# A causal mask applied by a VectorE multiply after the exponential, in place of a TensorE matmul before it

## The chip, the cores and the metric

The kernel runs on the 8 cores of one Trainium2 chip, two sequences per core, with no exchange between cores. The metric is the device time of the slowest core in microseconds. Each core has TensorE (PE in the rows, with its weight loads as PEld), VectorE (DVE), ScalarE (ACT), GpSimd (POOL) and SyncE (SP, which issues DMAs). Every engine works through its own list of instructions in the order in which the program wrote them, and waits on semaphores of the others.

## The reference

One transformer layer on 16 sequences of 2048 tokens with width 1024, 16 heads of 64:

```python
Q, K, V = x @ Wq.T, x @ Wk.T, x @ Wv.T          # split in 16 heads, rotary on Q and K
logits = einsum('bhnd,bhmd->bhnm', Q, K) / sqrt(64)
logits = where(causal, logits, -inf)
attn   = softmax(logits) @ V                    # then @ Wo.T
x = layernorm(x + attn)
h = gelu(x @ binarize(w1).T + b1)               # 4096 wide, weights mean(|w|) * sign(w)
x = layernorm(x + h @ binarize(w2).T + b2)
```

Only the line with `where(causal, ...)` is done in another way by the change.

## The kernel before

Each core does, for each of its two sequences, the projections with rotary (tiles of 128 tokens) and then attention. After both sequences it binarizes the two feed-forward weights, and then runs the feed-forward part in 8 blocks of 512 tokens.

**Attention.** The queries are cut in four blocks of 512, `Ts` = 0 to 3. In each block a loop runs over 8 pairs of heads, `hp` = 0 to 7, and in each pair a loop runs over steps `k`, one for each 128 keys: 4, 8, 12 and 16 steps in the four blocks. In a step TensorE computes the scores of both heads, keys on partitions and queries on columns, into two of three PSUM slots of psA (line 593); ScalarE takes the exponential with a bound as bias, into a bf16 tile of probabilities in SBUF (tile RB, line 616); and TensorE multiplies the values by the probabilities of the *previous* step into psE or psB (line 563). A column of ones in the values makes the 65th row of the result the sum of the probabilities. So the order on TensorE within step k is: scores of k, then probabilities times values of k-1.

**The mask.** The last four steps of each pair are on the diagonal. In step j of these four the scores are computed only for columns from 128*j on (512, 384, 256 and 128 columns), and the first 128 of these columns hold the triangle. Before, the mask is a second matmul into the same scores: the identity times a 128x128 tile `maskt` of zeros and -1e30 (line 604), two in each diagonal step, 512 in all. In block 0 all four steps of a pair are diagonal.

**The normalization of a pair** runs late, in the middle of the next pair. A list `queue` holds closures with a due number; at the top of each step at most two that are due are taken out. At step 0 of the next pair come ScalarE's Ln and Exp of the sums (lines 636 and 642), and at step 3 comes `norm_tail`: two VectorE operations that split the reciprocals in a high and a low bf16 part (lines 658 and 661), four TensorE matmuls that spread them over 64 partitions (line 669), a VectorE copy (line 680) and two VectorE products (lines 686 and 695). This is written into the program ahead of that step's scores, probabilities and everything else. At the end of a block eight more closures follow, the output projection, the residual and the layer norm (lines 482 to 528); they are taken out from step 3 of the first pair of the next block on.

Which engine waits for whom is written by hand: each operation gives the tokens that it waits for, and a wait holds back all that stands behind it on the same engine.

Of the kernel before, what the change touches and what calls it, by code (L numbers as in the profile page):

```python
# [10 lines left out]
ALU = mybir.AluOpType  # L11
AX = mybir.AxisListType

LN_EPS = 1e-5
NEG_BIG = -1.0e30


def cfg_full():
# [65 lines left out]
def build_program(cfg):  # L84
# [36 lines left out]
    ident = A("ident", [128, 128], BF16).ap()  # L121
    maskt = A("maskt", [128, 128], BF16).ap()
# [71 lines left out]
    kb = KB(nc)  # L194
    T, V, Sc, Sy, G = "tensor", "vector", "scalar", "sync", "gpsimd"

    def program():
# [21 lines left out]
        for s in range(NSEQ):  # L219
# [324 lines left out]
            for Ts in range(NSUPQ):  # L544
# [3 lines left out]
                for hp in range(NPAIR):  # L548
# [25 lines left out]
                    for k in range(nk):  # L574
                        sa = scnt[0] % 3
                        sb = (scnt[0] + 1) % 3
                        scnt[0] += 2
                        kstep[0] += 2
                        for _ in range(2):
                            if queue and queue[0][0] <= kstep[0]:  # L580
                                queue.pop(0)[1]()
                            else:
                                break
                        band_j = k - Ts * QS
                        coff = max(0, band_j) * 128
                        stmm = {}
                        for eh, sl in ((0, sa), (1, sb)):
                            ww = [psA_user.get(sl)]
                            if Ts == 0 and hp == 0 and k == 0 and eh == 0:
                                ww += p1_end + [m13]  # L590
                            stmm[eh] = kb.op(
                                T, lambda e, k=k, hp=hp, e64=eh * 64, sl=sl,
                                coff=coff, qw=qw: e.matmul(  # L593
                                    psA[:, sl * 512 + coff:sl * 512 + qw],
                                    k_fm[e64:e64 + 64,
                                         hp * S + k * 128:hp * S + (k + 1) * 128],
                                    q_fm[e64:e64 + 64,
                                         hp * S + q0 + coff:hp * S + q0 + qw],
                                    start=True, stop=(band_j < 0)),
                                waits=ww)  # L600
                        if band_j >= 0:
                            for eh, sl in ((0, sa), (1, sb)):
                                stmm[eh] = kb.op(
                                    T, lambda e, sl=sl, coff=coff: e.matmul(  # L604
                                        psA[:, sl * 512 + coff:
                                            sl * 512 + coff + 128],
                                        ident, maskt, start=False, stop=True),
                                    waits=[t_maskt] if (Ts == 0 and hp == 0
                                                        and eh == 0) else ())
                        if k > 0:  # L610
                            emit_pv(0, k - 1, prev_ex[0])
                            emit_pv(1, k - 1, prev_ex[1])
                        for eh, sl in ((0, sa), (1, sb)):
                            hh = 2 * hp + eh
                            ex = kb.op(Sc, lambda e, sl=sl, eh=eh, coff=coff,
                                       k=k, hh=hh, qw=qw: e.activation(  # L616
                                           pt_sb2[k % 2][:, eh * 512 + coff:
                                                          eh * 512 + qw],
                                           psA[:, sl * 512 + coff:sl * 512 + qw],
                                           AF.Exp,  # L620
                                           bias=mbb2[:, Ts * H + hh:
                                                     Ts * H + hh + 1],
                                           scale=SCALE),
                                       waits=[stmm[eh],
                                              pt_user.get((k % 2, eh))])
                            psA_user[sl] = ex
                            prev_ex[eh] = ex
                    pvm0 = emit_pv(0, nk - 1, prev_ex[0])
                    pvm1 = emit_pv(1, nk - 1, prev_ex[1])
                    if True:  # L630
# [390 lines left out]
def host_prep(cfg, n_cores, L0_attn_x, L0_attn_Wq, L0_attn_Wk, L0_attn_Wv,  # L1021
              L0_attn_Wo, L0_ffn_w1, L0_ffn_b1, L0_ffn_w2, L0_ffn_b2):
    NSEQ, S, D, H, DK, FF = (cfg[k] for k in ("NSEQ", "S", "D", "H", "DK", "FF"))
    NFC = FF // 128
    x = np.ascontiguousarray(np.asarray(L0_attn_x, dtype=np.float32))
    Wq = np.asarray(L0_attn_Wq, np.float32)
    Wk = np.asarray(L0_attn_Wk, np.float32)
    Wv = np.asarray(L0_attn_Wv, np.float32)
    Wo = np.asarray(L0_attn_Wo, np.float32)
    w1 = np.ascontiguousarray(np.asarray(L0_ffn_w1, np.float32))  # L1030
    w2 = np.ascontiguousarray(np.asarray(L0_ffn_w2, np.float32))
    b1 = np.asarray(L0_ffn_b1, np.float32)
    b2 = np.asarray(L0_ffn_b2, np.float32)

    perm = np.concatenate([np.concatenate([h * DK + np.arange(0, DK, 2),
                                           h * DK + np.arange(1, DK, 2)])
                           for h in range(H)])
    shared = dict(
        wqT=np.ascontiguousarray(Wq[perm].T),
        wkT=np.ascontiguousarray(Wk[perm].T),  # L1040
        wvT=np.ascontiguousarray(Wv.T),
        woT=np.ascontiguousarray(Wo.T),
        w1=w1, w2=w2,
        b1r=np.ascontiguousarray(b1.reshape(NFC, 128).T),
        b2b=np.ascontiguousarray(np.broadcast_to(b2, (128, D))),
        identd=np.eye(128, dtype=ml_dtypes.bfloat16),
        epsd=np.full((128, 1), LN_EPS, dtype=np.float32),
        tinyd=np.full((128, 1), 1e-30, dtype=np.float32),
        onesd=np.ones((1, 128), dtype=ml_dtypes.bfloat16),
        masktd=np.where(np.arange(128)[:, None] <= np.arange(128)[None, :],  # L1050
                        0.0, NEG_BIG).astype(ml_dtypes.bfloat16),
    )
    pos = np.arange(S, dtype=np.float64)
    inv = cfg["THETA"] ** (-np.arange(0, DK, 2, dtype=np.float64) / DK)
    ang = pos[:, None] * inv[None, :]
    shared["roped"] = np.ascontiguousarray(
        np.concatenate([np.cos(ang), np.sin(ang)], axis=1).astype(ml_dtypes.bfloat16))
    B = x.shape[0]
    per = B // n_cores
    assert per == NSEQ  # L1060
    return [dict(shared, xs=np.ascontiguousarray(x[c * per:(c + 1) * per]))
            for c in range(n_cores)]
# [10 lines left out]
```

How the kernel before makes its waits and increments, by code:

```python
    def _waits(self, waits):  # L48
        for tok in waits:
            if tok is None:
                continue
            if isinstance(tok, (list, tuple)) and tok and \
                    isinstance(tok[0], (list, tuple)):
                self._waits(tok)
                continue
            sem_name, val = tok
            if val > self.last_wait[sem_name]:
                self.eng[self.cur].wait_ge(self.sems[sem_name], val)
                self.last_wait[sem_name] = val
# [1 line left out]
    def op(self, engname, emit, waits=()):  # L61
        sem = {"tensor": "ct", "vector": "cv", "scalar": "cs",
               "gpsimd": "cg"}[engname]
        self.n[sem] += 1
        tok = (sem, self.n[sem])
        if self.cur == engname:
            self._waits(waits)
            emit(self.eng[engname]).then_inc(self.sems[sem], 1)
        return tok
# [1 line left out]
    def dma(self, engname, sem, out, in_, waits=()):  # L71
        self.n[sem] += 16
        tok = (sem, self.n[sem])
        if self.cur == engname:
            self._waits(waits)
            self.eng[engname].dma_start(out=out, in_=in_).then_inc(self.sems[sem], 16)
        return tok
```

## Time and profile before

| what | value |
|---|---|
| three runs, slowest core | 3623.43, 3627.91 and 3683.11 us; median 3627.91 us |
| the profiled execution: span of its slowest core (core 3) | 3622.0 us, 1.4 us under the fastest of the runs and 5.9 us under their median |
| all cores of it | 3604.8 to 3622.0 us, mean granted clock 0.782 to 0.788 |
| busy share of the span | PE 70%, DVE 28%, ACT 41%, POOL 6% |
| instructions on PE, DVE, ACT | 11026, 1392, 2338 |
| attention of the first sequence | about 306 to 1118 us of the span |

What the profiled execution took outside its span is not shown on its own, so its whole time is known only as 3622.0 us and a little more. The busy shares are means over stages with different limits, so what follows reads the attention stage by itself. In a timeline the bracket at the end of a row holds the idle time of that engine just ahead of the row and what ended it; "x2" means that two equal instructions were merged, with the time from the start of the first to the end of the last.

### The profile page before, as it was taken

To read this page: it belongs to the slowest core of one execution; us is meant where nothing else is said; L and a number is where in the kernel's file an instruction comes from. 1 tells how busy PE (TensorE), PEld (TensorE's weight loads), DVE (VectorE), ACT (ScalarE), POOL (GpSimd) and SP (SyncE) were. 2 spreads that over 40 slices of the span, in tenths; PEclk is the share of its full clock that TensorE was granted. 3 is DMA by queue.
4 is the path that set the end of the run, shared out by engine and by line. 5 is a ranking of instruction groups with operands and counts; after the bars stand their busy time and mean duration, and the time that the engine had idled before them with its cause. 6 is when DMAs were issued, how large, how long until landed. Compare 5 with 4: busy or idle time off the path is not lost.

```text
span 3622.0 us, 33689 instructions; the slowest of 8 cores (3604.8 to 3622.0 us)
## 1 busy us (share of the span) xinstructions
PE 2531.8 (70%) x11026; PEld 1018.7 (28%) x11026; DVE 1007.3 (28%) x1392; ACT 1502.6 (41%) x2338; POOL 233.0 (6%) x375
## 2 busy tenths in 40 slices
PE   2996575777866977576858843119797797887976
PEld 1442121222213432121212212114343343433432
DVE  0664323222124653323131136210202202112022
ACT  0555273755842545363738826233213122122130
POOL 0000000000000000000000001111120110201101
PEclk9995666777877985667778765559898898998988
DMA  7100101000011110101010025343321322323212
GB/s 131 42 24 4 44 10 45 7 21 31 3 32 64 36 47 12 43 11 42 4 43 9 4 83 186 110 123 104 128 93 71 122 100 103 95 94 137 86 55 93
DMA packets 68825, 225.35 MB, mean 62 GB/s; under 512 B 12210, under 2 KB 16306, under 8 KB 67634
## 3 DMA queue, kind: packets, MB, share of 16 engines
q0 software_dynamic: 32960, 117.46, 11.0%
q1 hardware_dynamic: 35698, 105.74, 8.3%
q8 instruction: 95, 1.56, 0.2%
q14 instruction: 72, 0.59, 0.1%
HBM read 185.42 MB, written 41.94 MB: 63 GB/s over the span
## 4 chain that ended last, share of the span: by engine, by line
PE 53%; DVE 16%; ACT 12%; issue 10%; DMA 7%; another core or an unknown queue 1%; DVEq 1%; SPq 0%; POOL 0%; ACTq 0%; POOLq 0%
PE psA L593 7%; PE psB L896 6%; PE psA L928 6%; PE psE L896 6%; PE psB L563 5%; PE psE L563 5%; DMA RS<-xs 4%; PE psA L482 4%; PE psE L928 3%; PE psB L928 3%; ACT RB L616 3%; ACT RS L636 2%; DMA RW<-w 2%; ACT RB L327 2%; PE psA L604 2%
## 5 line engine op out<-in xcount | busy, mean ns | idle before, releaser
L616 ACT ACTIVATE RB<-psA,kn 128x512 bf16<-128x512 f32 (+3 forms) x1280 | 711.5, 626 | 296.9 <-PE psA L593 198.5
L593 PE MATMUL psA<-RQ 64*128 64x512 bf16 (+3 forms) x1280 | 371.7, 438 | 206.5 <-ACT RB L616 196.5
L482 PE MATMUL psA<-RW,RB 128*128 128x512 bf16 x512 | 186.7, 530 | 235.1 <-DVE RS L494 195.3
L896 PE MATMUL psB<-RW,RQ 128*128 128x512 bf16 x1024 | 266.2, 407 | 119.7 <-ACT RW L903 108.8
L947 DVE TENSOR_TENSOR RS<-psA,b2s 128x1024 f32<-128x1024 f32 x16 | 18.8, 1219 | 920.4 <-PE psE L928 920.4
L928 PE MATMUL psA<-RW 128*128 128x512 bf16 x1024 | 262.8, 379 | 7.4 <-ACT RW L903 7.4
L269 PE MATMUL psA<-RW,RB 128*128 128x512 bf16 x1024 | 230.6, 384 | 42.1 <-DMA RW<-woT 28.8
L563 PE MATMUL psE<-RB,RQ 128*65 128x512 bf16 (+3 forms) x640 | 241.0, 457 | 16.9 <-ACT RB L616 15.3
L896 PE MATMUL psE<-RW,RQ 128*128 128x512 bf16 x1024 | 250.1, 388 | 0.0
L563 PE MATMUL psB<-RB,RQ 128*65 128x512 bf16 (+3 forms) x640 | 239.9, 454 | 9.7 <-ACT RB L616 8.0
L593 PEld LDWEIGHTS psA<-RQ 64*128 64x128 bf16 x1280 | 88.3, 97 | 554.1 <-issue 540.3
L869 ACT CAST RW<-psA 128x1024 bf16<-128x1024 f32 x32 | 32.4, 1012 | 444.0 <-PE psA L864 444.0
L658 DVE CAST RS<-RS 1x1024 bf16<-1x1024 f32 x64 | 43.6, 681 | 607.8 <-ACT RS L642 607.8
L76 POOL DMA_DIRECT2D RW<-bw2s x256 | 137.5, 538 | 990.3 <-PE psA L928 966.4
L896 PEld LDWEIGHTS psB<-RW,RQ 128*128 128x128 bf16 x1024 | 103.9, 103 | 256.7 <-issue 150.3
L519 ACT ACTIVATE stat<-stat,epsb 128x1 f32<-128x1 f32 x32 | 9.4, 295 | 385.7 <-DVE RS L514 385.7
L482 PEld LDWEIGHTS psA<-RW,RB 128*128 128x128 bf16 x512 | 58.7, 123 | 359.8 <-issue 343.1
L928 PE MATMUL psE<-RW 128*128 128x512 bf16 x512 | 152.3, 379 | 0.0
L928 PE MATMUL psB<-RW 128*128 128x512 bf16 x512 | 152.3, 379 | 0.0
L903 ACT ACTIVATE RW<-psB,b1s 128x512 bf16<-128x512 f32 x128 | 88.0, 687 | 141.5 <-PE psB L896 136.1
L269 PEld LDWEIGHTS psA<-RW,RB 128*128 128x128 bf16 x1024 | 98.9, 99 | 163.7 <-issue 52.7
L798 PE MATMUL psB<-ident,RB 128*128 128x128 bf16 x128 | 16.2, 307 | 179.3 <-DVE RB L790 144.1
(142 smaller groups left out, 2902.2 us busy)
## 6 DMA issues: line engine op xcount, KB each, us to landing
RW<-bw2s POOLq DMA_DIRECT2D x256, 256.0 KB, 2.8
RS<-xs SPq DMA_DIRECT2D x64, 512.0 KB, 3.8
x2s<-RS SPq DMA_DIRECT2D x32, 512.0 KB, 2.9
RW<-w POOLq DMA_DIRECT2D x32, 512.0 KB, 4.9
RW<-w POOLq DMA_DIRECT2D x8, 2048.0 KB, 9.6
RS<-x2s SPq DMA_DIRECT2D x16, 512.0 KB, 5.8
bw2s<-RB POOLq DMA_DIRECT2D x32, 256.0 KB, 3.5
RW<-x2s SPq DMA_DIRECT2D x16, 512.0 KB, 7.3
```

What stands on the lines that cost most here:

```text
L76: self.eng[engname].dma_start(out=out, in_=in_).then_inc(self.sems[sem], 16)
L269: return e.matmul(pdst[:, half * 512:(half + 1) * 512], x_fm[:, dc * 128:(dc + 1) * 128], wb[:, dc * 1024 + half * 512: dc * 1024 + (half ...
L327: sq = kb.op(Sc, lambda e, ro=ro: e.activation(tmpX, ro, AF.Square, bias=mxc[:, 3:4]), waits=[pv.get(("tmpX_r",)), t_mxz])
L482: bank=bank: e.matmul(bank, attn_sup[:, hp * 512 + j * 128: hp * 512 + (j + 1) * 128], wo_b[:, hp * 1024 + piece * 512: hp * 1024 + (piece ...
L563: pvps=pvps: e.matmul(pvps[0:65, eh * 512 + coff:eh * 512 + qw], v_tm4[:, k, hh, :], pt_sb2[k % 2][:, eh * 512 + coff: eh * 512 + qw], sta ...
L593: coff=coff, qw=qw: e.matmul(psA[:, sl * 512 + coff:sl * 512 + qw], k_fm[e64:e64 + 64, hp * S + k * 128:hp * S + (k + 1) * 128], q_fm[e64: ...
L604: T, lambda e, sl=sl, coff=coff: e.matmul(psA[:, sl * 512 + coff: sl * 512 + coff + 128], ident, maskt, start=False, stop=True),
L616: k=k, hh=hh, qw=qw: e.activation(pt_sb2[k % 2][:, eh * 512 + coff: eh * 512 + qw], psA[:, sl * 512 + coff:sl * 512 + qw], AF.Exp, bias=mb ...
L636: pvps=pvps, qw=qw: e.activation(lrv, pvps[64:65, e2 * 512:e2 * 512 + qw], AF.Ln, scale=2.0 ** 40, bias=tinyb[0:1, :]),
L896: e.matmul(ps[:, q0:q1], bw1T[:, dc * FF + fc * 128: dc * FF + (fc + 1) * 128], x2_fm[:, dc * SUP + q0:dc * SUP + q1], start=(dc == 0), st ...
L903: ge[fc] = kb.op(Sc, lambda e, fc=fc, ps=ps: e.activation(h_fm[:, fc * SUP:(fc + 1) * SUP], ps[:, 0:SUP], AF.Gelu, bias=b1s[:, fc:fc + 1], ...
L928: f2 = kb.op(T, lambda e, c=c, j=j, half=half: e.matmul(tile_ps[j][:, half * 512:(half + 1) * 512], h_fm[:, c * SUP + j * 128:c * SUP + (j ...
```

## The change

The mask tile becomes ones and zeros in place of zeros and -1e30. The 512 mask matmuls go. After the two exponentials of a diagonal step, two VectorE products multiply the 128 triangle columns of each head's probabilities by the mask tile, in place, and what TensorE waits for before it uses these probabilities is the product in place of the exponential.

```diff
                                     q_fm[e64:e64 + 64,
                                          hp * S + q0 + coff:hp * S + q0 + qw],
-                                    start=True, stop=(band_j < 0)),
+                                    start=True, stop=True),
                                 waits=ww)
-                        if band_j >= 0:
-                            for eh, sl in ((0, sa), (1, sb)):
-                                stmm[eh] = kb.op(
-                                    T, lambda e, sl=sl, coff=coff: e.matmul(
-                                        psA[:, sl * 512 + coff:
-                                            sl * 512 + coff + 128],
-                                        ident, maskt, start=False, stop=True),
-                                    waits=[t_maskt] if (Ts == 0 and hp == 0
-                                                        and eh == 0) else ())
                         if k > 0:
                             emit_pv(0, k - 1, prev_ex[0])
                             emit_pv(1, k - 1, prev_ex[1])
...
                             psA_user[sl] = ex
                             prev_ex[eh] = ex
+                        if band_j >= 0:
+                            for eh in range(2):
+                                blk = pt_sb2[k % 2][:, eh * 512 + coff:
+                                                    eh * 512 + coff + 128]
+                                prev_ex[eh] = kb.op(
+                                    V, lambda e, blk=blk: e.tensor_tensor(
+                                        blk, blk, maskt, ALU.mult),
+                                    waits=[prev_ex[eh], t_maskt])
...
         masktd=np.where(np.arange(128)[:, None] <= np.arange(128)[None, :],
-                        0.0, NEG_BIG).astype(ml_dtypes.bfloat16),
+                        1.0, 0.0).astype(ml_dtypes.bfloat16),
```

Lines move up by one or two in the new file: the scores are line 592, probabilities times values 562, the spreading matmuls 667, the five VectorE operations of `norm_tail` 656, 659, 678, 684 and 693; the new product is line 623.

On VectorE, the second and third pair of block 0 before (tile RS holds the reciprocals and, spread, the factors; psE and psB the results of two pairs):

```order
L658 CAST RS<-RS 1x1024
L661 TENSOR_TENSOR RS<-RS 1x1024
L680 COPY RS<-psE 64x1024
L686 SCALAR_TENSOR_TENSOR RB<-psE,RS 64x512
L695 SCALAR_TENSOR_TENSOR RB<-psE,RS 64x512
L658 CAST RS<-RS 1x1024
L661 TENSOR_TENSOR RS<-RS 1x1024
```

The same place now:

```order
L656 CAST RS<-RS 1x1024
L659 TENSOR_TENSOR RS<-RS 1x1024
L678 COPY RS<-psE 64x1024
L684 SCALAR_TENSOR_TENSOR RB<-psE,RS 64x512
L693 SCALAR_TENSOR_TENSOR RB<-psE,RS 64x512
L623 TENSOR_TENSOR RB<-RB,maskt 128x128 x8
L656 CAST RS<-RS 1x1024
L659 TENSOR_TENSOR RS<-RS 1x1024
```

Between two normalizations stand eight products: the two of the last step (k = 3) of one pair, and the six of steps 0 to 2 of the next.

On TensorE, from the spreading matmuls in one pair of block 0 to those in the next, before:

```order
L669 MATMUL psE<-RS,onesr 64x512 x4
L593 MATMUL psA<-RQ 128x128 x2
L604 MATMUL psA<-maskt,ident 128x128 x2
L563 MATMUL psB<-RB,RQ 65x256 x2
L563 MATMUL psB<-RB,RQ 65x128 x2
L593 MATMUL psA<-RQ 128x512 x2
L604 MATMUL psA<-maskt,ident 128x128 x2
L593 MATMUL psA<-RQ 128x384 x2
L604 MATMUL psA<-maskt,ident 128x128 x2
L563 MATMUL psE<-RB,RQ 65x512 x2
```

The same place now:

```order
L667 MATMUL psE<-RS,onesr 64x512 x4
L592 MATMUL psA<-RQ 128x128 x2
L562 MATMUL psB<-RB,RQ 65x256 x2
L562 MATMUL psB<-RB,RQ 65x128 x2
L592 MATMUL psA<-RQ 128x512 x2
L592 MATMUL psA<-RQ 128x384 x2
L562 MATMUL psE<-RB,RQ 65x512 x2
L592 MATMUL psA<-RQ 128x256 x2
L562 MATMUL psE<-RB,RQ 65x384 x2
L667 MATMUL psB<-RS,onesr 64x512 x4
```

The mask matmuls are gone and nothing else has another place; the spreading matmuls still stand ahead of the scores of step 3, which are the 128-column ones.

## Rows read from the trace of the kernel before

**Rows 1.** The page: its head, and the chain that ended last, by line.

```profile
span 3622.0 us, 33689 instructions; the slowest of 8 cores (3604.8 to 3622.0 us)
...
PE psA L593 7%; PE psB L896 6%; PE psA L928 6%; PE psE L896 6%; PE psB L563 5%; PE psE L563 5%; DMA RS<-xs 4%; PE psA L482 4%; PE psE L928 3%; PE psB L928 3%; ACT RB L616 3%; ACT RS L636 2%; DMA RW<-w 2%; ACT RB L327 2%; PE psA L604 2%
```

**Rows 2.** Busy time and granted clock (PEclk) in block 0 and block 3.

```profile
320.00:390.00 70.00, 54.10 (x194) 17.72 (x192) 30.81 (x35) 44.71 (x84) 0.00 (x0) 0.50 0.03 7
866.00:1048.00 182.00, 151.76 (x533) 46.56 (x533) 33.54 (x38) 145.34 (x252) 0.00 (x0) 0.80 0.01 3
```

**Rows 3.** Timeline, ScalarE, one pair of block 0 (start us, us, instruction, idle).

```profile
344.65 0.63 ACT L642 ACTIVATE RS<-RS 1x512 f32<-1x512 f32 x1
...
346.93 1.05 ACT L616 ACTIVATE RB<-psA,kn 128x384 bf16<-128x384 f32 x2 [0.36 <-PE psA L604]
348.43 0.84 ACT L616 ACTIVATE RB<-psA,kn 128x256 bf16<-128x256 f32 x2 [0.45 <-PE psA L604]
351.46 0.63 ACT L616 ACTIVATE RB<-psA,kn 128x128 bf16<-128x128 f32 x2 [2.19 <-PE psA L604]
```

**Rows 4.** Timeline, TensorE, the same pair, matmuls only.

```profile
349.01 1.91 PE L669 MATMUL psB<-RS,onesr 1*64 1x512 bf16 x4
350.86 0.29 PE L593 MATMUL psA<-RQ 64*128 64x128 bf16 x2
...
351.97 0.55 PE L563 MATMUL psE<-RB,RQ 128*65 128x128 bf16 x2
352.45 0.61 PE L593 MATMUL psA<-RQ 64*128 64x512 bf16 x2
```

**Rows 5.** Timeline, VectorE, the same pair, all of its work.

```profile
345.45 0.68 DVE L658 CAST RS<-RS 1x1024 bf16<-1x1024 f32 x1 [1.64 <-ACT RS L642]
346.23 1.21 DVE L661 TENSOR_TENSOR RS<-RS 1x1024 bf16<-1x1024 f32 x1
351.03 1.23 DVE L680 COPY RS<-psB 64x1024 f32<-64x1024 f32 x1 [3.58 <-PE psB L669]
352.36 0.68 DVE L686 SCALAR_TENSOR_TENSOR RB<-psB,RS 64x512 bf16<-64x512 f32 x1
352.97 0.67 DVE L695 SCALAR_TENSOR_TENSOR RB<-psB,RS 64x512 bf16<-64x512 f32 x1
```

**Rows 6.** Groups of VectorE by line and form: count, busy us, mean ns.

```profile
L313 DVE TENSOR_TENSOR RB<-RB,rope 128x512 bf16<-128x512 bf16 x64 | 27.2, 425 | 6.7
L510 DVE TENSOR_SCALAR stat<-stat 128x1 f32<-128x1 f32 x32 | 4.9, 154 | 3.4
```

**Rows 7.** Timeline, ScalarE, the diagonal steps of a pair of block 2.

```profile
694.92 2.46 ACT L616 ACTIVATE RB<-psA,kn 128x512 bf16<-128x512 f32 x4 [0.20 <-PE psA L604]
697.58 0.84 ACT L616 ACTIVATE RB<-psA,kn 128x256 bf16<-128x256 f32 x2 [0.20 <-PE psA L604]
698.67 0.63 ACT L616 ACTIVATE RB<-psA,kn 128x128 bf16<-128x128 f32 x2 [0.25 <-PE psA L604]
699.55 0.68 ACT L636 ACTIVATE RS<-psB,tinyb 1x512 f32<-1x512 f32 x1 [0.25 <-PE psB L563]
```

**Rows 8.** Timeline, TensorE: a masked step of block 1, an unmasked one of block 2.

```profile
461.60 0.61 PE L593 MATMUL psA<-RQ 64*128 64x512 bf16 x2
...
463.32 0.51 PE L593 MATMUL psA<-RQ 64*128 64x384 bf16 x2
...
689.05 0.61 PE L593 MATMUL psA<-RQ 64*128 64x512 bf16 x2
...
690.58 0.47 PE L593 MATMUL psA<-RQ 64*128 64x512 bf16 x2
```

**Rows 9.** The mask matmuls (line 604): who waited for them (us, times).

```profile
ACT RB L616: 89.7, 201
```

**Rows 10.** Timeline, the last diagonal step of the first pair of block 1.

```profile
450.95 0.81 DVE L528 TENSOR_SCALAR RS<-RS,stat 128x1024 f32<-128x1024 f32 x1 [0.79 <-ACT stat L524]
451.25 0.55 PE L563 MATMUL psE<-RB,RQ 128*65 128x128 bf16 x2 [3.89 <-ACT RB L616]
```

More of the change, by code:

```diff
@@ L14 @@
 LN_EPS = 1e-5
-NEG_BIG = -1.0e30
 def cfg_full():
```

## The prediction

> **What bounds the kernel now.** I read the head of the page first: the slowest core's span is 3622.0 us, 5.9 under the median of the runs, and the mask matmuls (L604) hold 2% of the chain that ended last, so some 72 us at most could come back [rows 1]. Only attention is touched, so I went on to its stages. In block 0 neither TensorE (54.1 of 70 us) nor ScalarE (44.7) is full, and the granted clock is 0.50, the lower level of 1.2 GHz, throughout; in block 3 ScalarE and TensorE are nearly full (145 and 152 of 182 us) and the clock is mostly at the upper level [rows 2]. VectorE is idle over half of each stage. So block 0 is set by what waits for what, and the other blocks by the rate of the exponentials, except in the narrow steps at the end of a pair.
>
> The timelines of one pair of block 0 show the chain. ScalarE waits before every pair of exponentials, 0.36, 0.45 and 2.19 us, each time put down to L604 [rows 3]. The long wait is not the mask's: the spreading matmuls L669 take TensorE from 349.01 to 350.86, and scores and mask of step 3 stand behind them [rows 4]. VectorE did the two splits (L658, L661) at 345.45 and 346.23, as soon as ScalarE's reciprocals were there, so the input of L669 had been ready for 1.6 us when it began; then VectorE was idle for 3.58 us, until L669 ended, and did its copy and two products from 351.03 to 353.64 beside TensorE's next work [rows 5]. Nobody waits for either part of the normalization now. That is the cover which the change takes away.
>
> **The price of a product.** No row has a 128x128 bf16 product in SBUF. The same operation on 512 columns takes 425 ns, and a one-column operation 154 [rows 6]. These are the two ends; on the line between them 128 columns take 154 + 271/4 = 222 ns, and I take 0.22 us. Around it lie two signals. From ScalarE's reciprocal (344.65 + 0.63) to L658 at 345.45 it was 0.17 us [rows 3, 5]; for VectorE to TensorE, which these rows don't show, I take 0.15. So the way from an exponential to its use becomes 0.17 + 0.22 + 0.15 = 0.54 us where it was one signal.
>
> By the Trainium skill (VectorE: DVE Perf Modes, The TRN2 errata) an operation from SBUF costs 58 cycles plus the columns over the speed-up, at 0.96 GHz; for 128 columns at double speed an estimate of 127 ns, and by the links counted below the whole would come out some 16 us lower than I forecast. The same formula gives 327 ns for 512 columns, where the row has 425, so the trace speaks against its fixed part.
>
> **What goes, block 0.** Without L604 ScalarE can start step 1 behind step 0, and step 2 when its scores end: the exponentials of step 2 start about 0.27 earlier than 348.43 and end near 349.00 in place of 349.27 [rows 3]. TensorE's next scores do not come sooner, since probabilities times values now waits for the product.
>
> **What is moved past what, block 0.** VectorE takes its list in order, and `norm_tail` is written at step 3, behind the products of steps 0 to 2, as the order of its rows shows. So L658 can no longer run at 345.45. The last product of step 2 ends at 349.00 + 0.17 + 0.22 = 349.39. Then the splits: L661 starts 0.78 behind L658 and takes 1.21 [rows 5], to 351.38. L669 starts at 351.53 in place of 349.01 [rows 4]: **2.52 us later**, with TensorE idle, since step 3 and the rest stand behind L669 on its list. The second wait follows. Copy and products (L680, L686, L695) now stand ahead of the two products of step 3. From L669 to the copy's start 2.02 us pass, then 1.33, then 0.61 to L695 [rows 4, 5], and 0.61 more until the next operation starts: 351.53 + 4.57 = 356.10. Product and signal, 0.37: probabilities times values of step 3 start at 356.47, where they started at 351.97 [rows 4]. That is **4.50 us later**, and the next pair's first scores keep their 0.48 behind them [rows 4]. The exponentials of step 3 hold nothing up: scores at 351.53 + 1.85, then 0.60 and 0.63 as before [rows 3, 4], done at 354.6. A pair took about 10 us (70 us hold 35 VectorE operations, five to a pair [rows 2]) and takes some 14.4 now. The first pair of a sequence has no normalization ahead of it; 7 pairs in each of 2 sequences do: 14 x 4.5 = **+63 us**.
>
> **Blocks 1 to 3.** There step 3 is not on the diagonal, so the products of a pair come after the tail's VectorE work; in block 1, where the diagonal begins at step 4, L695 ends 2.02 + 1.33 + 0.61 + 0.67 = 4.6 us after L669 starts [rows 4, 5], and the first exponential of step 4 not before 1.85 + 1.53 + 0.60 + about 0.6 = 4.6 [rows 3, 4, 8]. So only the step itself changes. In block 2 ScalarE loses waits of 0.20, 0.20 and 0.25 on L604 in the diagonal steps [rows 7]. Walked through with 0.54: four exponentials from 694.72 to 697.18, the second of them done near 695.98; TensorE uses it at 696.52, has the scores of step 10 begun 0.3 later, and the exponentials of step 10 follow at 697.2 (697.58 before), those of step 11 at 698.2 (698.67 before), and Ln near 699.4 (699.55 before): about -0.15 us, over 32 pairs of blocks 2 and 3 **-5 us**. In block 1 TensorE is still at the lower clock level in the first diagonal steps and paces them: 1.72 us with masks against 1.53 without [rows 8]; two such steps, less 0.1 for the late product, give -0.3, over 16 pairs **-5 us**. This is far less than the 89.7 us that ScalarE is said to wait for L604 [rows 9], of which 14 x 2.19 = 31 is L669's time and most of the rest becomes a wait for scores or products.
>
> **The first pair of block 1** carries the eight closures of the output projection. At its last step the layer norm's L528 stands ahead of the products on VectorE; it ends at 451.76, and TensorE went on at 451.25 [rows 10]. Now it goes on at about 451.76 + 0.37, 0.9 later, in 2 sequences: **+2 us**. In the steps before it TensorE waits for VectorE's residual sums anyway.
>
> **The sum:** 63 - 5 - 5 + 2 = +55 us on the span, 3677 us; on the median 3627.9 + 55 = **3682 us** (+1.5%). SP, POOL, the projections and the feed-forward part get nothing new. With the product at 154 ns, 0.07 less in two links of 14 pairs and in about three of 48 gives -12: 3670. At 425 ns, 0.20 more in the same links, some +34: 3716.
>
> **Rivals.**
> *A, slower.* In blocks 2 and 3 TensorE now stops for a few tenths before each use of a masked tile, and the clock, which is at the lower level early in each pair and rises later (mean 0.80 in block 3 [rows 2]), stays low through the diagonal steps. An unmasked step at the lower level took 1.53 us [rows 8]; ScalarE's own pace is 2.46/4 x 2 = 1.23 [rows 7]. Three steps of 0.3 in 32 pairs: +29, so 3711. It decides if some 20 of the 32 pairs lose the upper level there. Against it: in the rows of block 2 the exponentials of the diagonal follow at ScalarE's pace, so TensorE was not the limit there, and the walk finds its new stops short. The Trainium skill (TensorE: Matmul & The Clock Gate, A second HAM failure mode) says that short, frequent idling between groups of matmuls makes the clock swing; by that rule this rival would be the forecast.
> *B, not slower.* VectorE's waits are covered after all and the matmuls' time comes back: from the -10 of blocks 1 to 3 up to the 72 us of the chain, 3556 to 3618. For it: VectorE is idle more than half of the time. Against it: the list shows L658 behind the products, and nothing runs beside that wait.
> *C.* The product costs near 425 ns: about 3712.
> That the matmuls stay is excluded: no row of the new order has them.
>
> **How the numbers follow.** A measurement here tells 2%, or 73 us, from no change: below 3555 or above 3700. Forecast 0.72, with its own range 3665 to 3700; A 0.10; B 0.07; C 0.08; 0.03 for a gain or loss not thought of. Slower over 2%: A, most of C and a little of the forecast's upper edge, 0.19. Faster: the far end of B, 0.02. Within 2%: 0.79. The range 3655 to 3712 leaves out B, half of A, a third of C and the tails.
>
> **What would show it.** Pairs of block 0 longer by some 4.5 us; before L667 an idle of about 2.5 us ended by L659; before the 128-column L562 an idle of 2 to 2.5 us ended by L623, 14 times each; L623 near 220 ns; the pairs of blocks 2 and 3 shorter by 0.1 to 0.3. Pairs of block 0 as long as before would make the main term wrong; a lower clock in blocks 2 and 3 would be A.

## The result and the profile after

The changed kernel took 3752.76 us in the median of its runs, 3674.35 in the fastest; the kernel before took 3626.62 and 3622.79. In most runs of the changed kernel, the profiled one among them, one die ran at a lower clock and took longer, so the comparisons from here on leave such dies and runs out as far as they can, and of the trace core 3 of the other die is read. The ratio is 1.020, interval 1.0124 to 1.0275, from two of the six runs, 3674.35 and 3721.24 us; a second measurement, beside runs of the kernel before on the same chip, gave 1.0138, interval 1.006 to 1.0216. So it is slower; fastest run against fastest run by 1.4%, which is +51.5 us, where +55 was forecast (3682 us, between 3655 and 3712). The intervals leave open whether it is more or less than 2%.

Span and granted clock of core 3 and of its die in the changed kernel:

```profile
core 3: 3671.8 us, clock 0.769
die 0 (median of its cores): 3668.7 us, clock 0.768
```

Against the 3622.0 us of [rows 1] core 3 is 49.8 us longer. Its stretch of block 0 (columns: length; busy time and instructions of TensorE, its weight loads, VectorE, ScalarE, GpSimd; clock, DMA share, GB/s):

```profile
320.00:390.00 70.00, 32.76 (x100) 9.72 (x100) 29.28 (x64) 30.64 (x60) 0.00 (x0) 0.50 0.02 5
```

This answers to the first row of [rows 2]. In the same 70 us ScalarE did 60 instructions where it did 84, and TensorE was busy 32.8 us where it was 54.1. TensorE has less to do, but each pair also takes longer: the work became thinner, not faster. The clock is 0.50 as before, so it is no part of this loss.

The timeline of VectorE in one pair of block 0 of the changed kernel (start, length, engine, line, operation, output and input, count, idle time before it and what ended it), which answers to [rows 5]:

```profile
346.97 0.23 DVE L623 TENSOR_TENSOR RB<-RB,maskt 128x128 bf16<-128x128 bf16 x1 [0.25 <-ACT RB L606]
348.00 0.59 DVE L623 TENSOR_TENSOR RB<-RB,maskt 128x128 bf16<-128x128 bf16 x2 [0.81 <-ACT RB L606]
348.51 0.67 DVE L656 CAST RS<-RS 1x1024 bf16<-1x1024 f32 x1
349.29 1.22 DVE L659 TENSOR_TENSOR RS<-RS 1x1024 bf16<-1x1024 f32 x1
352.63 1.23 DVE L678 COPY RS<-psE 64x1024 f32<-64x1024 f32 x1 [2.13 <-PE psE L667]
353.96 0.68 DVE L684 SCALAR_TENSOR_TENSOR RB<-psE,RS 64x512 bf16<-64x512 f32 x1
354.57 0.67 DVE L693 SCALAR_TENSOR_TENSOR RB<-psE,RS 64x512 bf16<-64x512 f32 x1
355.17 0.34 DVE L623 TENSOR_TENSOR RB<-RB,maskt 128x128 bf16<-128x128 bf16 x2
```

The splits (L656, L659) now follow the products of step 2, and the two products of step 3 (355.17) come last, behind copy and products of the normalization. TensorE in the same pair, answering to [rows 4]:

```profile
347.26 0.85 PE L562 MATMUL psB<-RB,RQ 128*65 128x384 bf16 x2
350.65 1.88 PE L667 MATMUL psE<-RS,onesr 1*64 1x512 bf16 x4 [2.54 <-DVE RS L659]
352.46 0.29 PE L592 MATMUL psA<-RQ 64*128 64x128 bf16 x2
...
355.52 0.42 PE L562 MATMUL psB<-RB,RQ 128*65 128x128 bf16 x2 [2.21 <-DVE RB L623]
355.88 0.93 PE L592 MATMUL psA<-RQ 64*128 64x512 bf16 x3
```

Here stand the two waits of the forecast: 2.54 us for L659 before the spreading matmuls, 2.21 us for the products before probabilities times values of step 3. On core 3 all 14 pairs show them, the first with 2.53 or 2.54 us and the second with 2.20 to 2.56. And ScalarE, answering to [rows 3]:

```profile
344.00 0.63 ACT L640 ACTIVATE RS<-RS 1x512 f32<-1x512 f32 x1
...
347.42 0.84 ACT L606 ACTIVATE RB<-psA,kn 128x256 bf16<-128x256 f32 x2 [0.56 <-PE psA L592]
352.84 0.63 ACT L606 ACTIVATE RB<-psA,kn 128x128 bf16<-128x128 f32 x2 [4.58 <-PE psA L592]
355.96 0.68 ACT L634 ACTIVATE RS<-psB,tinyb 1x512 f32<-1x512 f32 x1 [2.49 <-PE psB L562]
```

The idle time of ScalarE ahead of step 3 grew from 2.19 to 4.58 us, and the one ahead of the Ln from 0.33 (at 352.41 in the trace of before) to 2.49.

The group of the products in the changed kernel (count, busy us, mean ns, idle time before them), and, in a view of its own, which matmuls of probabilities times values waited for them (us, times):

```profile
L623 DVE TENSOR_TENSOR RB<-RB,maskt 128x128 bf16<-128x128 bf16 x512 | 112.8, 224 | 411.4 <-ACT RB L606 396.8 <-issue 0.2
```

```profile
  PE psE L562: 29.3, 32
  PE psB L562: 24.1, 36
```

A product takes 224 ns; the two ends of [rows 6] were 154 and 425, and 222 was taken. A last view, ScalarE on the diagonal of a pair of block 2, answers to [rows 7]:

```profile
704.10 1.47 ACT L606 ACTIVATE RB<-psA,kn 128x256 bf16<-128x256 f32 x4 [0.21 <-PE psA L592]
706.15 0.68 ACT L634 ACTIVATE RS<-psE,tinyb 1x512 f32<-1x512 f32 x1 [0.58 <-PE psE L562]
```

The exponentials of the last two steps run without a gap (four in one row), and the Ln waits 0.58 where it waited 0.25: of what ScalarE won on the masks, a part is lost at the end of the pair, where two products stand between the last exponential and the last matmul.

To add up stages, each trace is divided at the first Ln of every pair (the ScalarE operation that opens its normalization). In us, means over the eight cores before and the four of die 0 in the changed kernel:

| kernel | to the first Ln | block 0, 14 intervals | blocks 1 to 3, 42 intervals | 6 intervals with the output projection | between the sequences | last Ln to the end | span |
|---|---|---|---|---|---|---|---|
| before | 313.0 | 137.7 | 865.5 | 447.4 | 321.8 | 1529.7 | 3615.1 |
| changed | 312.3 | 197.2 | 852.8 | 450.5 | 323.0 | 1532.8 | 3668.6 |

Block 0 lost 59.5, a pair now taking 14.1 us where it took 9.83; the pairs of the other blocks gained 12.7; 7.4 went elsewhere, and 0.7 came back ahead of the first Ln.

### The profile page after: what moved, and what is told of

Its sections match the earlier page's. It is cut to its first block, busy times and chain, and to the rows that moved or that the text cites. A ratio compares the mean times of both kernels' runs of the same rounds, so it can differ in the third digit from the quotient of the medians.

```text
span 3740.4 us, 34023 instructions; the slowest of 8 cores (3663.1 to 3740.4 us)
## 1 busy us (share of the span) xinstructions
PE 2598.8 (69%) x10514; PEld 1012.1 (27%) x10514; DVE 1117.2 (30%) x1904; ACT 1497.5 (40%) x2338; POOL 232.4 (6%) x375
## 4 chain that ended last, share of the span: by engine, by line
PE 53%; DVE 15%; ACT 11%; issue 11%; DMA 7%; another core or an unknown queue 1%; DVEq 0%; SPq 0%; POOL 0%; ACTq 0%; POOLq 0%
PE psA L926 6%; PE psB L894 6%; PE psE L894 6%; PE psA L592 5%; PE psE L562 5%; PE psB L562 4%; PE psA L268 4%; ACT RB L606 4%; DMA RS<-xs 4%; PE psA L481 3%; PE psE L926 3%; PE psB L926 3%; ACT RS L634 2%; DMA RW<-w 2%; PE psB L268 2%
## 5 line engine op out<-in xcount | busy, mean ns | idle before, releaser
L592 PE MATMUL psA<-RQ 64*128 64x512 bf16 (+3 forms) x1280 | 360.4, 455 | 189.5 <-ACT RB L606 183.3
L894 PE MATMUL psB<-RW,RQ 128*128 128x512 bf16 x1024 | 275.7, 418 | 121.0 <-ACT RW L901 110.0
L481 PE MATMUL psA<-RW,RB 128*128 128x512 bf16 x512 | 187.4, 532 | 233.7 <-DVE RS L493 151.4
L945 DVE TENSOR_TENSOR RS<-psA,b2s 128x1024 f32<-128x1024 f32 x16 | 18.8, 1219 | 965.6 <-PE psE L926 965.6
L268 PE MATMUL psA<-RW,RB 128*128 128x512 bf16 x1024 | 254.2, 412 | 41.3 <-DMA RW<-woT 29.2
L562 PE MATMUL psE<-RB,RQ 128*65 128x512 bf16 (+3 forms) x640 | 256.6, 469 | 35.2 <-DVE RB L623 27.8
L926 PE MATMUL psA<-RW 128*128 128x512 bf16 x1024 | 275.4, 393 | 7.4 <-ACT RW L901 7.4
L562 PE MATMUL psB<-RB,RQ 128*65 128x512 bf16 (+3 forms) x640 | 254.3, 460 | 33.6 <-DVE RB L623 24.0
L894 PE MATMUL psE<-RW,RQ 128*128 128x512 bf16 x1024 | 261.5, 402 | 0.0
L623 DVE TENSOR_TENSOR RB<-RB,maskt 128x128 bf16<-128x128 bf16 x512 | 112.9, 224 | 409.8 <-ACT RB L606 395.3
L901 ACT ACTIVATE RW<-psE,b1s 128x512 bf16<-128x512 f32 x128 | 88.0, 687 | 139.6 <-PE psE L894 139.6
```

The costliest lines, as they stand in the source:

```text
L268: return e.matmul(pdst[:, half * 512:(half + 1) * 512], x_fm[:, dc * 128:(dc + 1) * 128], wb[:, dc * 1024 + half * 512: dc * 1024 + (half ...
L481: bank=bank: e.matmul(bank, attn_sup[:, hp * 512 + j * 128: hp * 512 + (j + 1) * 128], wo_b[:, hp * 1024 + piece * 512: hp * 1024 + (piece ...
L562: pvps=pvps: e.matmul(pvps[0:65, eh * 512 + coff:eh * 512 + qw], v_tm4[:, k, hh, :], pt_sb2[k % 2][:, eh * 512 + coff: eh * 512 + qw], sta ...
L592: coff=coff, qw=qw: e.matmul(psA[:, sl * 512 + coff:sl * 512 + qw], k_fm[e64:e64 + 64, hp * S + k * 128:hp * S + (k + 1) * 128], q_fm[e64: ...
L623: V, lambda e, blk=blk: e.tensor_tensor(blk, blk, maskt, ALU.mult),
L894: e.matmul(ps[:, q0:q1], bw1T[:, dc * FF + fc * 128: dc * FF + (fc + 1) * 128], x2_fm[:, dc * SUP + q0:dc * SUP + q1], start=(dc == 0), st ...
```

## The experiments

Each was compared with the kernel before on the same chip. "Spans" are medians over the dies compared, in all runs of a kernel, and good to some tenths of a us.

**The controls.** The two kernels, unchanged, on the chip of the second round (c_before, c_after), and before alone once more on a third chip (c_before2), for a trace beside the others of that chip.

> The kernel before, unchanged, to see on this chip how far two profiles of one program differ in the pairs of blocks 1 to 3, in the first pairs of the blocks and in the later stages. In the run with TensorE masks in block 0 alone the pairs of blocks 1 to 3 were shorter by 0.1 to 0.4 us, 12 us in all, but the whole only by 2 to 4. Theory (the later stages and the first pairs of blocks differ from run to run by several us): first pairs and later stages as in that run, pairs of blocks 1 to 3 as in the first profile of before (15.8, 20.6, 25.4 us). Rival (the product makes the first pairs of blocks slower): first pairs as in the first profile of before, 1 us shorter.

> The change, unchanged, beside the kernel before and the other runs on one chip. Expected 50 us over before (ratio 1.014), pairs of block 0 at 14.1 us.

> The kernel before, unchanged, for its profile on the same chip: pairs 9.83, 15.8, 20.7 and 25.5 us.

Against itself, before gave 0.9991 (0.9942 to 1.0040), and one run of 3628.33 us on the third chip; the changed kernel gave the 1.0138 above, with spans of 3671.3 against 3622.4, +49. Its table differs from that of c_before by +59.5 in block 0 and -13.3 in blocks 1 to 3. So the two terms came out again to within a microsecond; the 6 intervals with the output projection did not (451.6 and 451.4 here, 447.4 and 450.5 in the table), so a few us in that column differ between measurements of one kernel. What c_before was to settle stays half open: its first pairs of blocks and its later stages (451.6, and 1531.2 behind the last Ln) lie between those of the first trace of before (447.4, 1529.7) and those of e1 below (453.5, 1534.5).

**Product in block 0 only (e7_ve_block0).** The matmul stays in blocks 1 to 3, with a second tile, `masktn`, for its zeros and -1e30. The diff is against the kernel before: the first condition is the matmul's, the second, added one the product's.

```diff
-                        if band_j >= 0:
+                        if band_j >= 0 and Ts > 0:
...
+                        if band_j >= 0 and not Ts > 0:
```

> The counterpart: the VectorE product in block 0 alone, TensorE masks in blocks 1 to 3. Theory: all of the loss and none of the gain, pairs of block 0 at 14.1 us, the others as before (15.8, 20.7, 25.5), the whole 60 us over before, about 10 over the change. Rival (part of the loss lies in blocks 1 to 3 or behind attention): less than 49 us over before.

Spans of 3680.2 against 3620.6, +59.6; fastest runs 3689.2 and 3626.75. Block 0 took 197.3, blocks 1 to 3 866.2, as before. No interval came out of these runs, but the term of block 0 stands by itself, nearly to the microsecond.

**Product everywhere but in block 0 (e1_te_block0, and again as e1b_te_block0).** The same two conditions the other way round, against the kernel before.

```diff
-                        if band_j >= 0:
+                        if band_j >= 0 and Ts == 0:
...
+                        if band_j >= 0 and not Ts == 0:
```

> Block 0 masked by the TensorE matmul as before, blocks 1 to 3 by the VectorE product as in the change (two mask tiles, zeros and -1e30 for the one, ones and zeros for the other). Theory (the loss is made in block 0, where the normalization's VectorE work waits behind the products and the products behind it; blocks 1 to 3 gain some 0.1 to 0.3 us a pair): 10 us faster than before, about 3612 us; pairs of block 0 at 9.83 us. Rival (each product on the way from exponential to use costs a little in every diagonal step of every pair, some 0.8 us a pair over 64 pairs): 48 of 64 pairs still pay, 39 us slower than before, about 3662 us.

> TensorE masks in block 0, products in blocks 1 to 3, once more, with a profile of the kernel before from the same chip beside it. In the first run its pairs were 12 us shorter in sum and the whole only 2 to 4. If the 12 us are real, 6 to 12 us under before here; if they are given back behind the pairs, 0 to 4 under before, with the first pairs of blocks, the stage between the sequences or the feed-forward part longer by the difference.

Ratios 0.9993 (0.9983 to 1.0002) and 1.0002 (0.9985 to 1.0019). The loss of block 0 is gone (137.7 in both), and blocks 1 to 3 keep their gain (853.5 and 854.1, against 865.9 in c_before2 on the chip of e1b), but by the spans the whole kernel is only some 1.6 us faster each time (3618.3 against 3619.9, 3618.9 against 3620.6), not the 10 that were expected. That gain is real in its stage and missing at the end, which is taken up below.

**Splits ahead of the products (e3_split_early).** `norm_tail` is cut in two; its splits are written two steps earlier, ahead of the products of step 1 on VectorE's list, as the trace shows.

```diff
-                        def norm_tail(hp=hp, h=h, gp=gp, qw=qw, pvps=pvps):
+                        def norm_split(gp=gp, qw=qw):
...
+                            pv[("rc3", gp)] = rc3
+
+                        def norm_tail(hp=hp, h=h, gp=gp, qw=qw, pvps=pvps):
+                            rc3 = pv[("rc3", gp)]
...
+                        queue.append((kstep[0] + 3, norm_split))
```

> The change, with the two splits of the normalization (lines 656 and 659) taken out at step 1 of the next pair, ahead of the products of steps 1 and 2, in place of step 3. Theory: the first of the two waits, 2.5 us of TensorE before the spreading matmuls in 14 pairs, goes, but the products of step 1 now wait some 1.2 us for the splits; pairs of block 0 shorter by about 1.3 us, the whole 18 us faster than the change, about 3655 us. Rival (price of the product in every pair): as the change, 3674 us.

Ratio 1.0072 (1.0059 to 1.0086); a pair of block 0 12.65 us, 1.45 less than in the changed kernel. The first wait vanished as the theory said, but not all of it was won. TensorE in e3:

```profile
368.54 0.82 PE L562 MATMUL psB<-RB,RQ 128*65 128x384 bf16 x2 [1.11 <-DVE RB L623]
369.29 1.91 PE L671 MATMUL psE<-RS,onesr 1*64 1x512 bf16 x4
...
374.20 0.42 PE L562 MATMUL psB<-RB,RQ 128*65 128x128 bf16 x2 [2.21 <-DVE RB L623]
```

The spreading matmuls wait for nothing now, but the products of step 1 stand behind 2 us of splits, and TensorE waits 1.11 for them one matmul earlier: 2.54 - 1.11 = 1.43, the gain measured. The second wait is untouched at 2.21.

**Copy and products behind the mask products (e4_tail_late).** In block 0 the second half of `norm_tail` is called behind the mask products of step 3 in place of ahead of them.

```diff
+                            if defer[0]:
+                                late.append(lambda: norm_out(rbm))
+                            else:
+                                norm_out(rbm)
...
+                        while late:
+                            late.pop(0)()
```

> The change, with copy and two products of the normalization (lines 678, 684, 693) in block 0 written behind the mask products of step 3 instead of ahead of them. Theory: the second wait, 2.2 us of TensorE before the last probabilities times values in 14 pairs, goes: 2 us less a pair of block 0, the whole 28 us faster than the change, about 3646 us. Rival: as the change, 3674 us.

Ratio 1.0066 (1.0053 to 1.0079); a pair 12.2 us, 1.9 less. TensorE in e4:

```profile
360.38 1.88 PE L672 MATMUL psB<-RS,onesr 1*64 1x512 bf16 x4 [2.53 <-DVE RS L664]
...
363.41 0.54 PE L564 MATMUL psE<-RB,RQ 128*65 128x128 bf16 x2 [0.36 <-DVE RB L626]
```

Now the first wait stands and the second is 0.36.

**Both (e5_both).** The diffs are those of e3 and e4.

> The change with both moves: the splits at step 1 of the next pair, and copy and products of the normalization behind the mask products of step 3 in block 0. Theory (two waits one behind the other, each removed by its own move): the gains add, 1.45 + 1.9 us a pair of block 0, pairs at 10.75 us, the whole 47 us under the change, within 5 us of before. Rival (the two moves take away the same wait): as the better of the two alone, 12.2 us a pair, 20 us over before.

Ratio 0.9983 (0.9940 to 1.0026), spans 3625.6 against 3622.4; a pair 10.79 us. The two gains add: 14.1 - 1.45 - 1.9 = 10.75. In a pair of e5 TensorE reads:

```profile
364.20 0.82 PE L564 MATMUL psB<-RB,RQ 128*65 128x384 bf16 x2 [1.11 <-DVE RB L626]
364.95 1.91 PE L676 MATMUL psE<-RS,onesr 1*64 1x512 bf16 x4
...
368.02 0.54 PE L564 MATMUL psB<-RB,RQ 128*65 128x128 bf16 x2 [0.37 <-DVE RB L626]
```

With every product still on VectorE, the whole kernel can't be told from the one before: 3.3 of the 4.25 us a pair are won back in block 0, and the gain of blocks 1 to 3 covers what is left. So over three quarters of the loss in block 0 was the order of VectorE's list, not the work put on it. The other 0.96 us a pair was not taken apart; the rows show TensorE waiting 1.11 and 0.37 for products.

**Products on GpSimd (e2_gpsimd).** Also the first six loads of w1 are issued on GpSimd ahead of the attention of the second sequence, so that they don't stand among the products.

```diff
-                                    V, lambda e, blk=blk: e.tensor_tensor(
+                                    G, lambda e, blk=blk: e.tensor_tensor(
```

> The same products on GpSimd, which has no other work in attention, so no VectorE list to stand in; the first six weight loads of the feed-forward part, which GpSimd issues, are written ahead of the second sequence's attention so that they do not wait behind the products. Theory: the order on VectorE was the loss, so pairs of block 0 come back to 9.5 to 10.5 us and the whole to 3605 to 3635 us, depending on the unmeasured price of a product on GpSimd (0.2 to 0.5 us). Rival (the product's way from exponential to use is the loss): no faster than the change, 3670 us or more, since a product on GpSimd is not cheaper than on VectorE.

Ratio 1.0103 (1.0079 to 1.0127). The products in e2, and TensorE in one of its pairs:

```profile
L630 POOL TENSOR_TENSOR RB<-RB,maskt 128x128 bf16<-128x128 bf16 x512 | 222.3, 450 | 1343.4 <-ACT RB L613 1338.7
```

```profile
342.37 0.60 PE L569 MATMUL psB<-RB,RQ 128*65 128x512 bf16 x1 [0.76 <-POOL RB L630]
...
344.01 1.91 PE L674 MATMUL psE<-RS,onesr 1*64 1x512 bf16 x4
...
347.31 0.67 PE L569 MATMUL psB<-RB,RQ 128*65 128x128 bf16 x2 [0.61 <-POOL RB L630]
```

Off VectorE's list both long waits are gone and a pair of block 0 takes 10.98, though one product takes 450 ns, twice the 224 of VectorE. That separates place from price: the dearer product in a free list costs 1.15 us a pair, the cheaper one in a list with the splits 4.25. Blocks 1 to 3 took 871.9, some 6 more than the 865.5 before and 19 more than the 852.8 of the changed kernel, so there the price tells. The whole kernel missed the range of 3605 to 3635 that was expected: 3660.02 in the fastest run, spans 3653.7 against 3619.9, +34. Block 0 has 16 of that, blocks 1 to 3 some 6, and the 6 intervals with the output projection some 10 (459.8); what made these longer no run shows.

**Each product done twice (e6_twice).** The second one multiplies by 0 or 1 once more, which changes no value.

```diff
+                                prev_ex[eh] = kb.op(
+                                    V, lambda e, blk=blk: e.tensor_tensor(
+                                        blk, blk, maskt, ALU.mult),
+                                    waits=[prev_ex[eh]])
```

> The change with each of the 512 products done twice in a row (a product with ones and zeros, so the second alters nothing); each link from exponential to use is longer by one product and one wait within VectorE, some 0.33 us. Theory (two links in series in 14 pairs of block 0, one to three in the 48 pairs of blocks 1 to 3): block 0 pairs +0.65 us, the others +0.3 to +1.0, the whole 25 to 57 us over the change. Rival (in blocks 1 to 3 the product is hidden beside the exponentials): block 0 alone, 9 us over the change.

Ratio 1.0301 (1.0215 to 1.0386); spans 3727.0, +56 over the changed kernel on that chip. The two groups in e6:

```profile
L627 DVE TENSOR_TENSOR RB<-RB,maskt 128x128 bf16<-128x128 bf16 x512 | 115.3, 225 | 55.0 <-DVE RB L623 2.5
L623 DVE TENSOR_TENSOR RB<-RB,maskt 128x128 bf16<-128x128 bf16 x512 | 114.1, 223 | 330.1 <-ACT RB L606 327.2 <-issue 0.8
```

A pair of block 0 grew by 1.09 us, where 0.65 was expected, and one of the other blocks by 34.7/42 = 0.83. So in blocks 1 to 3 the products lie on the path: an added product for each of two heads in four steps is 8 x 0.225 = 1.8 us of VectorE, and nearly half shows. Block 0 grew by 0.4 more than expected, since the products of both heads stand one behind the other on VectorE's list, which the expectation counted for one head. TensorE ahead of the spreading matmuls, and VectorE at step 3, in e6:

```profile
354.92 1.88 PE L671 MATMUL psE<-RS,onesr 1*64 1x512 bf16 x4 [2.97 <-DVE RS L663]
```

```profile
359.44 0.20 DVE L623 TENSOR_TENSOR RB<-RB,maskt 128x128 bf16<-128x128 bf16 x1
...
360.22 0.22 DVE L627 TENSOR_TENSOR RB<-RB,maskt 128x128 bf16<-128x128 bf16 x1
```

The first wait is 2.97 where it was 2.54 in the changed kernel (+0.43), and from the start of the first product of step 3 to the end of the last it is 1.00 us where it was 0.34 (+0.66): 1.09 together.

**Both masks in blocks 1 to 3 (e8_both_masks).** The matmul is kept in all blocks and the product added in blocks 1 to 3, so that e1 and e8 differ only by these matmuls in blocks 1 to 3. Against the kernel before, the matmul's condition is as it was, and the product's is added:

```diff
+                        if band_j >= 0 and Ts > 0:
```

> TensorE mask matmuls in all blocks as before, and in blocks 1 to 3 the VectorE products too (they alter nothing there, since what is masked is already zero). With products in blocks 1 to 3 and no matmuls the granted clock of their pairs was 0.61, 0.68 and 0.77 where before had 0.66, 0.75 and 0.79, and of the 512 output-projection matmuls about 340 ran over 500 ns where before had about 302. If the missing matmuls cost the clock: clock and count as before (0.66, 0.75, 0.79; 302). If TensorE's stops for the product cost it: 0.61 to 0.62, 0.68 to 0.70, 0.77 and 320 to 340. By both the pairs of blocks 1 to 3 lengthen, by 0.1 to 0.5 us against before, since the matmul's time stays and the product's comes on top: the whole 5 to 20 us over before.

Ratio 1.0048 (1.0031 to 1.0065), spans 3636.1 against 3617.3, +18.8; pairs of blocks 1 to 3 +0.42 each. What this one was for is the clock. The same three stretches (blocks 1, 2, 3) of core 4, first before (c_before2), then e1b, then e8; the clock is the third number from the right:

```profile
480.00:570.00 90.00, 68.24 (x247) 20.35 (x246) 24.69 (x28) 64.17 (x115) 0.00 (x0) 0.70 0.02 4
640.00:785.00 145.00, 118.24 (x421) 35.05 (x419) 30.45 (x36) 112.74 (x197) 0.00 (x0) 0.75 0.02 4
880.00:1040.00 160.00, 135.79 (x487) 42.02 (x486) 26.41 (x30) 131.37 (x229) 0.00 (x0) 0.80 0.01 3
```

```profile
480.00:570.00 90.00, 69.16 (x205) 18.44 (x204) 35.44 (x74) 64.15 (x115) 0.00 (x0) 0.61 0.02 4
640.00:785.00 145.00, 123.17 (x369) 32.77 (x368) 43.70 (x92) 112.82 (x199) 0.00 (x0) 0.66 0.02 4
880.00:1040.00 160.00, 133.56 (x426) 39.16 (x425) 40.92 (x88) 130.15 (x229) 0.00 (x0) 0.77 0.01 3
```

```profile
480.00:570.00 90.00, 69.33 (x245) 21.06 (x245) 34.17 (x73) 63.88 (x115) 0.00 (x0) 0.66 0.02 4
640.00:785.00 145.00, 119.91 (x420) 35.70 (x420) 43.42 (x91) 110.85 (x193) 0.00 (x0) 0.73 0.02 4
880.00:1040.00 160.00, 137.07 (x478) 42.03 (x477) 37.23 (x78) 130.19 (x226) 0.00 (x0) 0.79 0.01 3
```

In block 2 e1b has 52 matmuls fewer than before and yet more busy time of TensorE, 123.17 against 118.24, since more of the rest run at the lower level: the clock is 0.66 where it was 0.75. In e8 the stops for the products are there too, and the matmuls as well: 0.73. Over the pairs of all cores the means in blocks 1, 2 and 3 are 0.658, 0.748 and 0.790 before (c_before2), 0.614, 0.679 and 0.767 in e1b, and 0.647, 0.725 and 0.776 in e8. So neither of the two expected outcomes holds alone: in blocks 1 and 2 the fall comes mostly from the matmuls that are missing, and less from the new stops; in block 3 the stops count for more.

## Why the prediction was right, step by step

**Block 0, +63: measured +59.5**, 4.25 us a pair against 4.50. By its links: counted from the Exp of the sums that opens each pair (344.00 here, 344.65 in [rows 3]), the spreading matmuls began 6.65 us after it and not 4.36, 2.29 later (forecast 2.52), and probabilities times values of step 3 another 1.91 (forecast 1.98): from L667 at 350.65 to 355.52 it is 4.87, where [rows 4] have 351.97 - 349.01 = 2.96. The first link is shorter because L656 starts 0.08 before the recorded end of the last product (348.00 + 0.59 and 348.51), which the walk did not count, and because the exponentials of step 2 ended 4.26 after that Exp (347.42 + 0.84), where 4.35 was forecast. e7 shows the term alone, e3, e4 and e5 take out its two waits one by one and together, and e2 shows that they do not come with the price of the product.

**The product, 222 ns: 224.** The line between the two ends of [rows 6] held. The Trainium skill (VectorE: DVE Perf Modes, The TRN2 errata) has beside the 58 cycles of its table a measured fixed part of about 150; with that an estimate for 128 columns at double speed is (150 + 64)/0.96 = 223 ns. The trace, with 224, agrees with that estimate and not with the 127 from the 58 cycles.

**Blocks 1 to 3, -10: measured -12.7 and -13.3.** By pairs: block 1 from 15.8 to 15.47 (-0.3 forecast), block 2 from 20.65 to 20.5 (-0.15), block 3 from 25.4 to 25.0 (-0.15). Only block 3 was taken too small. These are 14 pairs of each block; the forecast of -10 counts the first pairs of blocks too, and for these 42 it makes 14 x 0.3 + 28 x 0.15 = 8.4.

**The rest, +2: measured between +4 and +7.** The term itself is there. In the first pair of block 1 TensorE now waits for the product ahead of the last probabilities times values, and the product stands behind the layer norm's work:

```profile
481.99 0.43 PE L562 MATMUL psE<-RB,RQ 128*65 128x128 bf16 x2 [4.88 <-DVE RB L623]
```

[rows 10] have 3.89 in this place; in the second sequence of the same core it is 5.11 against 4.01. That is 2.1 us together. What lies above it, 2 to 5 us, is of the size of what the kernel before differs by from measurement to measurement in the column of the output projection alone: 447.4, 450.2 and 451.6.

**The sum, +55: +51.5** between the fastest runs, +49 and +50 between spans. The mechanism was right; the largest misses, 3.5 us in block 0 and 3 in blocks 1 to 3, go the same way, and the 2 to 5 us that came on top elsewhere go the other way, so it is in part luck that the sum is as close as it is.

**Rival A** had the sign of the clock right, the cause of it in the smaller part and the price wrong. Over the pairs of block 2 the mean clock of the cores fell from 0.747 to 0.692 (0.745 to 0.679 in the second measurement), in block 3 from 0.80 (0.79) to 0.77. A put this down to TensorE's stops for the products; with these stops and the matmuls both (e8) block 2 kept 0.725, so the stops alone are worth a third of the fall there. And the pairs still got shorter, since ScalarE sets their pace there, as the forecast said against it. **Rival B** is excluded: the loss of block 0 was there in both profiles of the changed kernel and in e7, and went only where VectorE's list was changed (e3, e4, e5), left (e2) or spared (e1). **Rival C** is excluded by the 224 ns; its time stands in the prediction as 3716 and as 3712, and the first is what its 34 us give.

**What the forecast did not ask:** what else changes outside of the pairs. In e1 and e1b the gain of blocks 1 to 3 is lost again there. From c_before2 to e1b the pairs of blocks 1 to 3 give -11.8, the time ahead of the first Ln +0.6, the 6 intervals with the output projection +3.7, the stretch between the sequences +1.3, and the time behind the last Ln +4.1. The products that these 6 intervals hold too are not the reason: e8 has them there and took 447.9. One line runs slower by about as much: the output projection's matmuls, on core 3 of c_before2 and of e1b:

```profile
L482 PE MATMUL psA<-RW,RB 128*128 128x512 bf16 x512 | 181.1, 517 | 235.3 <-DVE RS L494 195.2 <-DMA RB<-RB 39.8
```

```profile
L485 PE MATMUL psA<-RW,RB 128*128 128x512 bf16 x512 | 191.6, 541 | 233.7 <-DVE RS L497 152.7 <-DVE RB L636 41.5 <-DMA RB<-RB 39.2
```

Over all eight cores the mean is 525 ns in c_before2 and 527 in before, 544 in e1b and 542 in e1, and 526 and 524 where the matmuls of blocks 1 to 3 stayed (e7, e8); 19 ns x 512 = 10 us. By stage these matmuls make 3.5, 2.9 and 3.4 us of it, where 3.7, 1.3 and 4.1 are missing, so the size fits and the place roughly. But the lower clock in blocks 1 to 3 alone does not bring it about: the changed kernel, e3, e4 and e5 have the same products there and as few matmuls, and show 532 to 534, against 530 in c_before, whose cores lie between 509 and 549. In e5 the gain came through: block 0 is 13.3 above c_before, and the whole only 0.5 by the means of the two traces, 3.2 by the spans. No run took the clock alone away, so where the gain of e1 and e1b went is not shown.

## What to carry to other kernels

An operation that moves to a mostly idle engine is not priced by that engine's busy share (44% here, 30.8 of 70 us in [rows 2]) but by its place on that engine's list: look at what is already written behind it, and who waits for that. Here the product of 0.22 us cost 4.25 us a pair because two pieces of an old step came to stand behind it and ahead of it, and writing these pieces elsewhere gave 3.3 us of it back. And matmuls that are taken out of a loop which another engine paces can cost clock, as blocks 1 and 2 show here (0.748 to 0.679 in block 2); count them as a gain only where TensorE sets the pace.

## What was not expected of the hardware

- Fewer matmuls made TensorE busier: 369 matmuls took 123.17 us in block 2 of e1b, 421 took 118.24 before, at mean granted clocks of 0.66 and 0.75, where 0.5 is the level of 1.2 GHz and 1 that of 2.4.
- On GpSimd the same 128x128 product took 450 ns, on VectorE 224; 512 of each were timed.
- Two products in a row on VectorE, 128 columns each, are 0.34 us long together when both inputs are ready (355.17 in the timeline above), 0.11 less than two times 0.224: the records of neighbours overlap.
